# A four-layer graph network on one core: the large transfers of three stages issued in pieces of at most 1024 bytes

**Profile.** How to read it: one execution, slowest core, us unless ns; L and a number is a source line. 1 busy time by engine, 2 the same in 40 slices (tenths; PEclk the granted TensorE clock), 3 DMA queues, 4 the chain that set the end, 5 groups by cost and what they waited for, 6 DMA issues and landing times. The chain is left out here.

```text
span 7850.4 us, 146182 instructions
## 1 busy us (share of the span) xinstructions
PE 5056.8 (64%) x52963; PEld 4364.1 (56%) x52964; DVE 5309.6 (68%) x8983; ACT 1622.3 (21%) x2875; POOL 5006.3 (64%) x4394
## 2 busy tenths in 40 slices
PE   3666666666642433436664269999966777777777
PEld 2454545444432333435554169999955666666665
DVE  6888888888864444535555566667656888888883
ACT  0121112121110110211114110000023343334333
POOL 4777777777765778146666145555505888888870
PEclk8777877787776666567776589999957999999995
DMA  3233333323222333121114011111103333333330
GB/s 129 102 119 107 113 107 113 116 105 120 100 68 76 102 109 114 23 60 26 26 25 127 14 23 28 28 27 28 27 7 120 106 106 106 101 103 106 105 91 9
DMA packets 325822, 612.63 MB, mean 78 GB/s; under 512 B 158417, under 2 KB 250408, under 8 KB 308776
## 3 DMA queue, kind: packets, MB, share of 16 engines
q1 hardware_dynamic: 173770, 477.84, 17.8%
q0 software_dynamic: 141056, 124.52, 7.5%
q10 hardware_dynamic: 10554, 4.04, 0.2%
HBM read 531.33 MB, written 216.25 MB: 95 GB/s over the span
## 5 line engine op out<-in xcount | busy, mean ns | idle before, releaser
L318 POOL DMA_INDIRECT pay_d<-row,place x1632 | 1712.9, 1050 | 580.7 <-issue 576.7
L1637 POOL DMA_INDIRECT g_x<-xg_d,g_row x510 | 651.2, 1277 | 570.2 <-PE g_win L1657 337.3
L1657 PE MATMUL g_win<-g_hot,y_part 128*128 128x128 bf16 x14994 | 861.4, 220 | 117.8 <-DVE g_hot L1706 100.2
L2058 POOL DMA_INDIRECT m_from_src<-from_src_d,m_row x510 | 678.9, 1331 | 405.0 <-issue 402.9
L1657 PEld LDWEIGHTS g_win<-g_hot,y_part 128*128 128x128 bf16 x14994 | 855.3, 99 | 122.1 <-DVE g_hot L1706 101.4
L397 PE MATMUL win<-onehot,val 128*128 128x128 f32 x4998 | 750.3, 309 | 170.4 <-DVEq L498 165.9
L397 PEld LDWEIGHTS win<-onehot,val 128*128 128x128 f32 x4998 | 677.6, 217 | 306.6 <-DVEq L498 221.1
L2061 POOL DMA_INDIRECT m_from_dst<-from_dst_d,m_row x510 | 706.2, 1385 | 155.5 <-issue 150.7
L647 POOL DMA_INDIRECT r_x<-in_x,r_row x510 | 615.0, 1206 | 252.9 <-issue 155.2
L1064 POOL DMA_INDIRECT sorted_d<-s_row,s_place x510 | 508.3, 997 | 306.1 <-DVE s_place L1158 159.2
L368 PE MATMUL pair<-hot_hi,hot_lo 128*128 128x392 bf16 (+3 forms) x1632 | 268.3, 338 | 624.0 <-DVE hot_hi L434 624.0
(11 more groups left out here) (402 smaller groups left out, 11425.7 us busy)
## 6 DMA issues: line engine op xcount, KB each, us to landing
m_hot_t<-drow_d SPq DMA_DIRECT2D x52, 1568.0 KB, 7.4
scan_d<-in_none SPq DMA_DIRECT2D x51, 1034.2 KB
lo_row<-lo_d SPq DMA_DIRECT2D x51, 1024.0 KB
m_grid<-pay_d SPq DMA_DIRECT2D x52, 882.0 KB, 4.6
pay_d<-in_fill SPq DMA_DIRECT2D x51, 882.0 KB
grid<-pay_d SPq DMA_DIRECT2D x51, 882.0 KB
pay_d<-in_fill SPq DMA_DIRECT2D x51, 720.0 KB
row<-in_pay SPq DMA_DIRECT2D x51, 576.0 KB
```

Of the source, the lines that this page charges most:

```text
L318: pool.indirect_dma_start(a["pay_d"][:, :], bass.IndirectOffsetOnAxis(ap=place[j][:, c:c + 1], axis=0), row[j][:, c, :], None).then_inc(ro ...
L1637: pool.indirect_dma_start(xs[j][:, c, :], None, a["xg_d"][:, :], bass.IndirectOffsetOnAxis(ap=row[j][:, c, AT_SRC:AT_SRC + 1].bitcast(i32) ...
L1657: last = mm(win[:, h, 0:W], k.y[q][:, t, h * P:(h + 1) * P], hot[u][:, s, :], start=(t == 0 and q == 0), stop=(t == NT - 1 and q == 2))
L2058: pool.indirect_dma_start(ps_x[j][:, c, :], None, a["from_src_d"][:, :], bass.IndirectOffsetOnAxis(ap=row[j][:, c, AT_SRC:AT_SRC + 1].bitc ...
```

**Timings so far.**

| | us |
|---|---|
| median of 3 runs | 7863.32 (7856.91 to 7863.48) |
| the profiled execution: its own time, its span | 7851.98, 7850.4 |
| first pass: first to last start of a scatter (L318) | 86.6 to 2295.4, 51 blocks |
| listed edges of layer 0: first to last start of a gather (L647) | 2334.7 to 3163.4, 51 blocks |
| layer 3: first to last start of a gather (L2061) | 5949.6 to 7642.9, 51 blocks |
| busy in all: DVE, PE, POOL, ACT | 5309.6, 5056.8, 5006.3, 1622.3 |
| busy from 300 to 1200 us: DVE, POOL, PE | 731.14, 697.39, 567.19 of 900 |
| busy from 5900 to 7650 us: POOL, DVE, PE | 1385.14, 1382.65, 1328.70 of 1750 |

**Task.**

```python
# layer 0: two weighted sums over the edges
h_low  = relu(segment_sum(w_low[:, None]  * (x @ W_low)[src],  dst, n))
h_high = relu(segment_sum(w_high[:, None] * (x @ W_high)[src], dst, n))
h_mlp  = relu(x @ W_mlp)            # mixed by an attention over the three
x = layernorm(x + out)
# layer 1: sum, mean and max of edge_attr by src, then an MLP
# layer 2: x + relu(conv), four gaussian kernels of the degrees of src and dst
# layer 3: a message for each edge, summed, then a gated update
xe = concatenate([x[src], x[dst], edge_features], axis=-1)
messages = relu(xe @ W1.T + b1) @ W2.T + b2
agg = segment_sum(messages, dst, n)
x = layernorm(x + gru(agg, x))
```

**Patch.** Nine DMA issues of three stages get `max_dma_last_dim=1024`. Where a row of a transfer was one piece (7056 bytes of a grid, 5760 of a list, 4608 of a block's edges, 8192 and 12544 of the two broadcast rows, about 1 MB of zeros cut by the DMA's own rule), no piece is now larger than 1024 bytes. Sizes, order, queues and semaphores stay as they were.

```diff
+PIECE = 1024
 # placing
                     sp.dma_start(grid[j][:, :, :].rearrange("p s w -> p (s w)"),
-                                 gv[at(b)].rearrange("b l w -> (b l) w")).then_inc(grid_in[j], 16)
+                                 gv[at(b)].rearrange("b l w -> (b l) w"), max_dma_last_dim=PIECE).then_inc(grid_in[j], 16)
...
-                    sp.dma_start(lo_row[:, :], a["lo_d"][at(b), :].to_broadcast([P, BE])).then_inc(lo_in, 16)
+                    sp.dma_start(lo_row[:, :], a["lo_d"][at(b), :].to_broadcast([P, BE]), max_dma_last_dim=PIECE).then_inc(lo_in, 16)
...
-                                 a["pay"][at(b)].rearrange("b p w -> (b p) w")).then_inc(row_in[j], 16)
-                    sp.dma_start(gv[at(b)].rearrange("b l w -> (b l) w"), fg).then_inc(filled[j], 16)
-                    sp.dma_start(sv[at(b)].rearrange("b p w -> (b p) w"), fs).then_inc(filled[j], 16)
+                                 a["pay"][at(b)].rearrange("b p w -> (b p) w"), max_dma_last_dim=PIECE).then_inc(row_in[j], 16)
+                    sp.dma_start(gv[at(b)].rearrange("b l w -> (b l) w"), fg, max_dma_last_dim=PIECE).then_inc(filled[j], 16)
+                    sp.dma_start(sv[at(b)].rearrange("b p w -> (b p) w"), fs, max_dma_last_dim=PIECE).then_inc(filled[j], 16)
 # layer0_rest
-                    sp.dma_start(zv[at(b)], a["none"]).then_inc(cleared, 16)
-                    sp.dma_start(dv[at(b)], a["far"]).then_inc(cleared, 16)
+                    sp.dma_start(zv[at(b)], a["none"], max_dma_last_dim=PIECE).then_inc(cleared, 16)
+                    sp.dma_start(dv[at(b)], a["far"], max_dma_last_dim=PIECE).then_inc(cleared, 16)
 # layer3_edges
-                    sp.dma_start(hot_t[j][:, :], a["drow_d"][at(n)].rearrange("n s p -> n (s p)").to_broadcast([W, NT * P])).then_inc(drow_in[j], 16)
+                    sp.dma_start(hot_t[j][:, :], a["drow_d"][at(n)].rearrange("n s p -> n (s p)").to_broadcast([W, NT * P]), max_dma_last_dim=PIECE).then_inc(drow_in[j], 16)
...
-                                 gv[at(b)].rearrange("b l w -> (b l) w")).then_inc(grid_in, 16)
+                                 gv[at(b)].rearrange("b l w -> (b l) w"), max_dma_last_dim=PIECE).then_inc(grid_in, 16)
```

**After the run.** New time over old: 1.0048, so close to no change.

| | before | after |
|---|---|---|
| median, first measurement (8 runs each) | 7866.13 us | 7904.49 us (7898.21 to 7909.0) |
| ratio, 95% interval | | 1.0048 (1.0037 to 1.0059): 38 us slower |
| median, measured again (11 and 7 runs) | 7865.53 us | 7886.24 us (7874.56 to 7895.01) |
| ratio, 95% interval | | 1.0027 (1.0016 to 1.0038): 21 us slower |
| span of the profiled execution (first measurement) | 7850.4 us | 7904.2 us |

The kernel is slower, and 39.7 of the 53.8 us between the two profiled executions lie in one stage: the listed edges of layer 0. (The profiled execution of the kernel before took 7851.98 us, 14 us less than the median, so the stages are compared with each other and not with the medians.) The page of the kernel after has the lines that answer to the earlier trace rows. GpSimd's work is what it was, to 2%.

What follows compares the result with a forecast made beforehand. The prediction took all three stages to be bound by GpSimd writing indirect DMA descriptors. It summed -25 us in layer 0 and +10 us for the grid's way back to -15 us: 7848 us, range 7775 to 7935.

Steps and rivals of the forecast that it cites:

- small packets would let the gathers through sooner: Layer 0: packets cut to 1 KB, so scatters' and gathers' small packets wait less in the burst; about 25 us less.
- GpSimd had 59 us to spare in layer 0's listed edges: Layer 0's listed edges: GpSimd's 615.0 and 155.2 us in 829 leave 59 us room, about 25 of it taken as gain.
- small pieces cost little: DMA transfers: 336 KB in 384-byte pieces land in 2.6 us, 882 KB in 7056-byte pieces in 4.6; 0.4 us a load allowed.
- the first pass and layer 3 would hardly move: First pass and layer 3: GpSimd's chain fills 2207 of 2209 us and 1696 against 1693; no gain there.
- the grid's way back: Loop of two blocks from a place to scatter, grid load and the place two blocks on: 51 x 0.2 = 10 us more.
- The strongest way to a slower kernel: 1 KB packets at half rate: grid lands about 2.6 us later, loop grows 1.3 us a block, 66 us more, 7930 us.

**Why the prediction was wrong.**

Predicted were 15 us less; the kernel took 38 us more when first measured and 21 us more when measured again. The main cause of the loss is one transfer: scan_d's clear, 1034 KB from HBM to HBM in each block of layer 0's listed edges, cut to pieces of at most 1024 bytes. Cut alone it made the kernel 17 us slower; with every other transfer cut and this one whole, the kernel was 5 us slower, within its interval of no change.

- **That small packets would let the gathers through sooner, worth 25 us in layer 0: this step failed.** It took the burst's length as given. In the burst looked at, the cut clears kept the DMA engines as busy at a lower rate (share about 1 at 176 to 234 GB/s, against 278 to 330 GB/s whole), so it lasted some 3 us longer, and the features of the block whose gathers end in it came 6.5 us after the last gather instruction, not 2.8. VectorE's wait for features rose from 273 to 314 us instead of falling. The Trainium skill, "DMA: Bandwidth & Descriptors", section "Queues, rings and completion order", has each engine take turns between the queues that have work, a whole packet from each; a packet there is a group of typically 9 to 17 descriptors, which need not be what a profile counts as a packet. The traces agree as far as that one queue's burst delays another queue's transfers: with the clear moved to ScalarE's queue at the same moment, cutting it still delayed the gathers, which are in GpSimd's queue, by 2.6 us (2.0 to 4.6) and 4.4 us (3.3 to 7.7).
- **That GpSimd had 59 us to spare in layer 0's listed edges, of which 25 could be won: this failed too.** Of the 59 us, 57.3 are one wait before the fourth block, while VectorE is still in a loop that opens the stage, and the kernel after has it as well (57.2 us). In all other blocks of the stage GpSimd waited 2.1 us for rows in sum, so hardly anything was left to win. A second chain was just as tight: features land, VectorE frees a buffer 9.0 us later, the row is there after 3.3 us more, GpSimd starts. What is late in that chain is late in the stage: GpSimd's idle time before one such block went from 0.56 to 3.19 us, and the 2.1 us of waits became 58.8.
- **That small pieces cost little: right for the transfers read, not for the clears.** The two rows read were a load and a store of SBUF, and for the load of layer 3's grid the reading held: 4.6 us to landing became 4.9. No row was read for the transfer from HBM to HBM, the largest of its stage, and the sum has no term for it; the packets of 4.6 to 16 KB that the prediction names leave it out too, since its pieces were of about 33 KB when whole (an estimate, worked out below). With both clears at 4096 bytes the loss was gone (7871.65 us against 7872.97), with both at 1024 it was 19 us.
- **That the first pass and layer 3 would hardly move, being bound by GpSimd: right.** They took 2.5 and 3.5 us more in the first profile. Layer 3 took 1693.3 to 1707.1 us in the eight kernels that leave its transfers whole, so its 3.5 us are not told apart from none. Every cut but scan_d's came to 5 us. The 10 us allowed for the grid's way back were not seen in the first pass, though the DMA engines' share there rose from 0.31 to 0.38.
- **The strongest way to a slower kernel was put in the wrong place.** It had packets at half the rate delay the grid, for 66 us. The rate did fall, but what it delayed was the gathers beside the clears, in a stage where the prediction had only a gain.
- **The size.** The clears give 17 to 19 us and the rest about 5, as the second measurement of the whole change did. Of the other 17 us of the first one, most go by the profiles to the same stage, in which the DMA engines were busy for 481 us and not 419. In that measurement transfers that the change leaves alone took longer too. Why is open.

**What to carry to other kernels.**

Transfers that nobody waits for still set the time of those that share the DMA engines with them: before changing a bulk clear, ask whose last packets land while it runs, and what hangs on them. Before taking the difference between a stage's length and an engine's work for room, look whether it is spread over the blocks or one wait, as the 57 us here. Read the price of smaller pieces from a transfer of the same kind and piece length; where it rises, move the burst to a moment at which no gather ends (the cut clear issued by ScalarE about 4 us after a block's features were taken cost nothing that can be told, 7868.91 us against 7866.42) or keep its pieces large.

**What the runs showed of the hardware.**

- Clears from HBM to HBM lost rate when cut to at most 1024 bytes but not at 4096: in stretches of 2 us of single bursts 278 to 330 GB/s whole, up to 355 at 4096, 171 to 289 at 1024. Over the whole stage scan_d's cut clear held all 16 engines 2.3 us a block longer when cut alone (an estimate, from 412 and 293 us over 51 blocks). At 1024 the added 1312 packets a clear fit 32 packets of 33,096 bytes turned into 1344 of 788 bytes (an estimate from the packet counts and the 1,059,072 bytes of a clear). The Trainium skill, "DMA: Bandwidth & Descriptors", section "Specifications", puts the least size for full rate at 512 bytes. These pieces are larger and don't reach it, so here the measurement decides.
- Two measurements of the same kernel gave 38 and 21 us of loss, while the kernel before agreed within 1 us (7866.13 and 7865.53). The one with the larger loss had its cut clears at 176 to 234 GB/s, not 235 to 289, in the burst compared.
- An added 328,832 packets in the first pass, in drel_d's clear and in layer 3 cost at most a few us. In the first pass the whole change held the engines 3.1 us a block longer (an estimate from the shares 0.31 and 0.38), almost as much as the 3.7 in the listed edges, but nothing tight ended in its bursts.
